# Two conditioned blocks on one core: the written order of all parts replaced by another

## The chip, the cores and the metric

The kernel runs on one core of one Trainium2 chip. What counts is the device time of one execution in microseconds, the median over runs. The kernel before took 772.68, 778.1 and 779.45 us in its three runs, so its median is 778.1 us.

## The reference, cut to what matters

There are 16 batches of 256 tokens with 256 features. Each goes through two blocks. The first (L0) is attention and a two-layer MLP of width 1024, both scaled, shifted and gated by rows that come from `cond`. The second (L1) has ternary weights and activations rounded to integers, a linear recurrence along the tokens in place of attention, and an MLP with a gate; its six modulation rows come from a chain of six layers on the vector `c`.

```python
cond = jnp.concatenate([t, c], axis=-1) @ Wc + bc                    # L0
a1, g1, be1, a2, g2, be2 = jnp.split(cond[:, None, :], 6, axis=-1)
h = _layernorm(x, ln1_g, ln1_b) * (1.0 + g1) + be1
Q, K, V = h @ Wq + bq, h @ Wk + bk, h @ Wv + bv
x = x + a1 * (softmax(Q @ K.T / sqrt(dim)) @ V)
h = _layernorm(x, ln2_g, ln2_b) * (1.0 + g2) + be2
x = x + a2 * gelu(gelu(h @ W1 + b1) @ W2 + b2)

h = _bitlinear(silu(c), wa0, na0)                                    # L1: the conditioning chain
h = _hgrn_mlp(h, wa1, na1, wa2, na2)
h = _rmsnorm(_bitlinear(h, wa3, na3, ba3), wr, 1e-06)
s_msa, sc_msa, g_msa, s_mlp, sc_mlp, g_mlp = split(_bitlinear(h, wa4, na4, ba4), 6)
mx = _layernorm(x) * (1 + sc_msa) + s_msa                            # L1: per batch
f = sigmoid(_bitlinear(mx, wf, nf))
i = silu(_bitlinear(mx, wi, ni)) * (1 - f)
o = _hgrn_scan(i, f)                                                 # h[t] = f[t] h[t-1] + i[t]
o = _rmsnorm(o, gn, 1e-05) * silu(_bitlinear(mx, wg, ng))
x = x + g_msa * _bitlinear(o, wo, no_)
mlp_in = _layernorm(x) * (1 + sc_mlp) + s_mlp
x = x + g_mlp * _hgrn_mlp(mlp_in, wm1, nm1, wm2, nm2)
```

`_bitlinear` normalises its input, rounds it to integers by the row's largest magnitude, and multiplies with weights rounded to -1, 0 and 1 by the mean of their magnitudes. `_hgrn_mlp` computes `silu(gate) * y` between two such layers.

## The kernel before

The work is cut by hand into small parts: one part is what one engine does for one step of one batch, for instance `z_u0:14` (GpSimd multiplies the first half of the hidden rows of batch 14 by a weight) or `am_u:14` (VectorE takes the largest magnitudes of both halves). One table, `ORDER` (lines 6 to 169), holds all 2351 parts as `name:batch`. Every engine walks the whole table and issues the parts that are its own (`run_pipeline`, line 200, called by each engine at line 484). An engine's instructions run in the order in which they were issued; between engines there are semaphores. So the table alone decides which part of which batch an engine does next, and a part that waits holds up all that its engine has behind it.

```python
for entry in order.split():
    name, _, i = entry.partition(":")
    if name in parts:
        parts[name](Batch(int(i or 0)))
```

In the long middle of the table the same sequence comes back for each batch with the numbers raised by one. Several batches are in work at once: while batch b is in the attention of L0, the first half of L1 works on about b-3 and its MLP on about b-4. Eight buffers for x3 lie between the two blocks (`RING`); most other buffers exist once or twice, and a part waits until the buffer's last reader is through.

The names that the prediction uses, with the lines of the kernel before:

- L0 on PE: `up0` to `up3` and `down0`, `down1` (L1554, L1563), scores and values (L1495, L1502), float transposes (L1482). On ACT: `exp` (L835), `g0` to `g3` (L852), `gelu2` (L861).
- The conditioning chain, layer n: `adaN_z` (VectorE multiplies and takes the largest magnitude, L1369 and L1370), `adaN_sq` (ACT sums squares, L796), `adaN_r` (POOL), `adaN_q` (VectorE rounds, L1379 to L1384), `adaN_T` (PE transposes, L1711), `adaN_qT` (VectorE copies, L1397), `adaN_mm` (PE, L1729 and L1730; for the last layer the twelve parts `ada5_b0` to `ada5_b11`, L1744 and L1745), `adaN_y` (VectorE scales the result, L1405, L1412, L1390). Between them the weights are made ternary: `abs_*` sums magnitudes (ACT L764, VectorE L1288), `sumK` and `meanK` follow (PE L1682, VectorE L1301), `tern_*` rounds (VectorE L1324 to L1339).
- SP loads the weights (`load_g0` to `load_g3`, `load_wm1`, L503), the twelve row blocks of wa4 (`load_a0` to `load_a11`, L539; five of them a second time, `load_b7` to `load_b11`, L545), stores the six modulation rows (`store_rows1`, L554) and loads them back for each batch, spread over 128 partitions (`load_rows1`, the first three rows, L576; `load_rows2`, the last three, L581). `mx_a` (VectorE, L1012) is the first part of L1 in a batch and waits for them.
- L1, first half: `z_i`, `z_f`, `z_g` (POOL, L701), `am_i`, `am_f`, `am_g` (VectorE, L1032), `scales_ifg` (VectorE, writes `qa_dx` at L1044), rounding and gates on ACT (L913, L889), `scan` (VectorE, L1161), `gate_o` (VectorE, L1181), `x4` (POOL, L724).
- L1, MLP: `ln4_moments`, `ln4_rstd`, `my_a`, `my_b` (VectorE and POOL), `z_m` (POOL, L729), `quant_m` (writes `qm_dx` at L1044), `qTm_mm` (PE, L1474), `gates` and `val` (PE, L1638), `u0` to `u3` (VectorE, L1212), `z_u0`, `z_u1` (POOL, L734), `u_rstd` (POOL), `am_u` and `quant_u` (VectorE, L1032 and L1060), `qT_u0` to `qT_u3` (PE, L1653), `y_mm` (PE, L1502), `gate_u`, `x5`, `store`.

## Time and profile before

| | |
|---|---|
| runs | 779.45, 778.1, 772.68 us |
| median | 778.1 us |
| profiled execution, first to last instruction (span) | 771.0 us |
| PE, matmuls busy | 650.5 us (84%) |
| PEld, weight loads busy | 511.3 us (66%) |
| DVE (VectorE) busy | 584.7 us (76%) |
| ACT (ScalarE) busy | 556.5 us (72%) |
| POOL (GpSimd) busy | 433.2 us (56%) |
| granted clock of TensorE, mean | 0.931 of full speed |
| HBM read and written | 55.4 MB |

The span comes from one profiled execution. Its own time, counted as the runs count it, isn't shown; the runs lie 1.7 to 8.4 us above the span.

How to read the rows below. A row of busy time by stretch has the start and end of the stretch and its length in us, then for PE, PEld, DVE, ACT and POOL the busy us with the number of instructions in brackets, then the granted clock of TensorE, the busy share of the DMA engines and GB/s. A row of the chain or of a timeline starts with the time and the duration in us; what stands in square brackets at its end is the idle time before it and what ended it. A row of waits has the line that waited, what it waited for, the us in all, the number of times and the longest. A row of a group has the line, the engine, the operation, what it writes and reads, the count, the busy us and the mean ns of one instruction.

### The profile page before, as it was taken

The page shows a single profiled execution, that of the slowest core. Times are in us where ns is not written, and L with a number is a line of the kernel's source. Part 1 is how long each engine was busy: PE and PEld are TensorE (multiplying, and loading weights), DVE is VectorE, ACT ScalarE, POOL GpSimd, SP SyncE. Part 2 cuts the span into 40 slices and gives each one's busy share as a digit, 9 for nine tenths or more (in the row PEclk, how much of TensorE's full clock was granted, in tenths as well). Part 3 has the DMA queues.
Part 4 walks back from the last instruction along what each step waited for, and adds up shares of the span by engine and source line. Part 5 has one row for each costly group of instructions (what it writes and reads, how often), then busy time and mean ns, then how long its engine had stood idle before and what let it go on. Part 6 is the DMA issues. An engine that isn't in the chain of part 4 may idle for free.

```text
span 771.0 us, 12750 instructions
## 1 busy us (share of the span) xinstructions
PE 650.5 (84%) x3682; PEld 511.3 (66%) x3709; DVE 584.7 (76%) x1429; ACT 556.5 (72%) x1200; POOL 433.2 (56%) x646
## 2 busy tenths in 40 slices
...
DMA packets 19476, 56.18 MB, mean 73 GB/s; under 512 B 2976, under 2 KB 3808, under 8 KB 18640
## 3 DMA queue, kind: packets, MB, share of 16 engines
...
q10 hardware_dynamic: 288, 0.52, 0.2%
q14 instruction: 37, 0.30, 0.1%
...
## 4 chain that ended last, share of the span: by engine, by line
PE 67%; DVE 8%; issue 8%; ACT 7%; POOL 7%; DMA 2%; SPq 0%; POOLq 0%; ACTq 0%; DVEq 0%
PE bank L1502 16%; PE bank L1554 13%; PE bank L1563 12%; PE bank L1495 8%; PE bank L1482 5%; PE bank L1638 4%; PE bank L1693 3%; PE bank L1474 2%; POOL arena L701 2%; DVE arena L1161 2%; PE bank L1653 2%; POOL arena L734 2%; ACT arena L764 1%; PE bank L1744 1%; PE bank L1745 1%
## 5 line engine op out<-in xcount | busy, mean ns | idle before, releaser
L1554 PE MATMUL bank<-arena,w 128*128 128x256 f32 x512 | 124.5, 389 | 0.9 <-ACT arena L852 0.6
L1563 PE MATMUL bank<-arena,w 128*128 128x256 f32 x512 | 116.8, 381 | 3.7 <-ACT arena L852 3.7
L1554 PEld LDWEIGHTS bank<-arena,w 128*128 128x128 f32 x512 | 96.9, 194 | 18.4 <-issue 1.7
L1563 PEld LDWEIGHTS bank<-arena,w 128*128 128x128 f32 x512 | 95.0, 190 | 16.6 <-ACT arena L852 4.6
L701 POOL TENSOR_TENSOR arena<-arena,rows 128x512 f32<-128x512 f32 x48 | 60.8, 1268 | 48.4 <-DVE arena L1022 48.2
L1482 PE MATMUL bank<-ident,arena 128*128 128x128 f32 x448 | 68.8, 287 | 14.5 <-ACT arena L835 3.3
L734 POOL TENSOR_TENSOR arena<-arena,rows 128x1024 f32<-128x1024 f32 x32 | 75.3, 2355 | 7.2 <-ACT arena L934 7.2
L661 POOL TENSOR_TENSOR ln_ve<-ln_mv,eps_ln 128x2 f32<-128x2 f32 x32 | 6.3, 197 | 126.3 <-DVE ln_mv L1004 126.3
L1638 PE MATMUL bank<-tern_wm,arena 128*128 128x512 bf16 x229 | 64.3, 383 | 15.0 <-DVE arena L1212 9.3
L1482 PEld LDWEIGHTS bank<-ident,arena 128*128 128x128 f32 x448 | 53.0, 147 | 29.4 <-DVE arena L1161 9.2
L1502 PE MATMUL bank<-arena 128*128 128x256 f32 x256 | 65.0, 399 | 4.8 <-ACT arena L845 4.8
L852 ACT ACTIVATE arena<-bank,b 128x256 f32<-128x256 f32 x128 | 51.5, 465 | 20.8 <-PE bank L1554 20.7
L926 ACT ACTIVATE arena<-bank,qm_dq 128x512 f32<-128x512 f32 x64 | 44.1, 689 | 26.5 <-PE bank L1638 25.2
L913 ACT ACTIVATE arena<-arena,round_col,qa_qs 128x256 f32<-128x256 f32 x96 | 50.2, 590 | 12.3 <-DVE qa_qs L1053 11.9
L1502 PEld LDWEIGHTS bank<-arena 128*128 128x128 f32 x256 | 49.6, 199 | 12.5 <-ACT arena L845 5.7
L999 DVE BATCH_NORM_STATS2 ln_st<-arena 128x6 f32<-128x256 f32 x128 | 47.8, 415 | 13.2 <-DMA arena<-x_dram 8.4
L1212 DVE SCALAR_TENSOR_TENSOR arena<-bank,qm_dq,arena 128x512 f32<-128x512 f32 x64 | 47.3, 740 | 13.8 <-issue 8.3
L869 ACT ACTIVATE arena<-arena 128x256 bf16<-128x256 f32 x96 | 39.0, 413 | 20.7 <-DVE arena L1022 14.0
L817 ACT ACTIVATE arena<-bank,mod_shift,mod_scale 128x256 f32<-128x256 f32 x64 | 32.7, 569 | 29.0 <-PE bank L1482 29.0
L1638 PEld LDWEIGHTS bank<-tern_wm,arena 128*128 128x128 bf16 x256 | 22.7, 98 | 40.5 <-issue 23.5
L1653 PE MATMUL bank<-identh,arena 128*128 128x128 f16 x256 | 22.4, 239 | 29.3 <-DVE arena L1060 27.7
L1474 PE MATMUL bank<-identh,arena 128*128 128x128 f16 x320 | 31.4, 231 | 18.6 <-ACT arena L913 10.3
...
## 6 DMA issues: line engine op xcount, KB each, us to landing
...
```

The costliest lines, as they stand in the source:

```text
L701: gp.tensor_tensor(z3[j], mx, over_tokens(nrow[("ni", "nf", "ng")[j]]), ALU.mult).then_inc(s["z3_ready"], 1)
L734: gp.tensor_tensor(u[:, k, :], u[:, k, :], nrow["nm2"], ALU.mult).then_inc(s["u2_ready"], 1)
L852: last = sc.activation(g[:, 2 * q + m, :], bank[3 - q % 2][:, m * S:(m + 1) * S], ACT.Gelu, bias=b1[:, 2 * q + m:2 * q + m + 1])
L913: last = sc.activation(z3[j][:, h, :], z3[j][:, h, :], ACT.Identity, bias=round_col[:, 0:1], scale=QN["a"]["qs"][:, j, h:h + 1])
L999: last = ve.bn_stats(st[:, j, :], src[:, j, :])
L1212: ve.scalar_tensor_tensor(out=u[:, k // 2, (k % 2) * 512:(k % 2 + 1) * 512], in0=bank[6][:, :], scalar=QN["m"]["dq"][:, 0, k // 2:k // 2 + ...
L1482: last = te.transpose(out[:, a * 256 + b_ * P:a * 256 + (b_ + 1) * P], src[:, b_, a * P:(a + 1) * P], ident_[:, :])
L1495: last = te.matmul(bank[bk_][:, m * S:(m + 1) * S], w[:, k, m * P:(m + 1) * P], x[:, k, :], start=k == 0, stop=k == C - 1)
L1502: last = te.matmul(bank[bk_][:, j * D:(j + 1) * D], xT[:, k, j * P:(j + 1) * P], w[:, k, :], start=k == 0, stop=k == K - 1)
L1554: last = te.matmul(bank[3 - q % 2][:, m * S:(m + 1) * S], w1[:, k, (2 * q + m) * P:(2 * q + m + 1) * P], h2T[:, k, :], start=k == 0, stop= ...
L1563: last = te.matmul(bank[3][:, c * S:(c + 1) * S], w2[:, k, c * P:(c + 1) * P], g[:, k, :], start=k == 0, stop=k == HC - 1)
L1638: last = te.matmul(bank[bk_][:, :], qTm[:, k, q // 2 * P:(q // 2 + 1) * P], tern["wm1"][:, k, col:col + 512], start=k == 0, stop=k == C - 1)
```

## The change

The table `ORDER` is replaced by another. It holds the same 2351 parts, each once. In its sequence VectorE's steps that use the SBUF port it shares with GpSimd are kept apart from GpSimd's long steps. In its middle it no longer repeats the same sequence for each batch. No part computes anything else than before, and no buffer is added. Three loads wait for their store in the first two batches, where before only the first batch did, or none:

```diff
 ORDER = """
-probT_mm:1 ada2_y ada3_z vec6 abs_a3 gate2:0 back:0 x3:0 ada3_sq probT:1 ada3_r ln3_moments:0 av_mm:1 ada3_q ln3_rstd:0 x2:1
...
+load_a7 exp:1 vec5 ada2_y probT_mm:1 ada3_z ada3_sq down1:0 abs_a2 ada3_r ada3_q ln1_norm:2 load_a9 load_x:3 probT:1 load_a3
...
             def load_rows0(b):
...
-                if b.i == 0:
+                if b.i < 2:
                     sp.wait_ge(s["rows0_stored"], 16)
...
             def load_rows1(b):
-                if b.i == 0:
+                if b.i < 2:
                     sp.wait_ge(s["rows1_stored"], 16)
...
             def load_rows2(b):
                 wait(sp, s["t2_ready"], b.back(2))
+                if b.i < 2:
+                    sp.wait_ge(s["rows1_stored"], 16)
```

The lines of the changed kernel stand two to four lower in number than those of the kernel before.

Three places follow as the engines meet them. The first is PE's queue in layer 2 of the conditioning chain, before. L1563 are the two down parts of batch 0, L1711 is `ada2_T`, L1729 and L1730 begin `ada2_mm`.

```order
L1502 MATMUL bank0<-arena0 128x256 x4
L1563 MATMUL bank3<-arena0,w2 128x256 x8
L1711 MATMUL bank5<-identb,arena1 128x16 x7
L1563 MATMUL bank3<-arena0,w2 128x256 x8
L1729 MATMUL bank6<-arena1 16x256
L1730 MATMUL bank6<-tern_wm2,arena1 16x256
```

The same queue in the changed kernel, from the last pairs of `ada2_mm` (L1727, L1728) on; L1561 are the down parts.

```order
L1727 MATMUL bank6<-arena1 16x256
L1728 MATMUL bank6<-tern_wm2,arena1 16x256
L1727 MATMUL bank6<-arena1 16x256
L1728 MATMUL bank6<-tern_wm2,arena1 16x256
L1561 MATMUL bank3<-arena0,w2 128x256 x8
L1480 MATMUL bank1<-ident,arena0 128x128 x4
L1561 MATMUL bank3<-arena0,w2 128x256 x8
L1709 MATMUL bank5<-identb,arena1 128x16 x2
```

Both down parts have moved behind `ada2_T` and `ada2_mm`, which stand directly one after the other now.

The second place is SP's queue behind the store of the modulation rows, before: L554 stores them, L576 is `load_rows1`, L581 `load_rows2`, L568 and L560 are loads of L0.

```order
L554 DMA rows1_d<-rows1_out 16x1536
L576 DMA arena1<-rows1_d 128x768
L560 DMA arena0<-x_dram 128x512
L576 DMA arena1<-rows1_d 128x768
L568 DMA arena0<-rows0_d 128x512
L560 DMA arena0<-x_dram 128x512
L581 DMA arena1<-rows1_d 128x768
```

The same place in the changed kernel (L551 stores, L572 is `load_rows1`, L579 `load_rows2`, L565 is `load_rows0`).

```order
L551 DMA rows1_d<-rows1_out 16x1536
L579 DMA arena1<-rows1_d 128x768
L565 DMA arena0<-rows0_d 128x512
L572 DMA arena1<-rows1_d 128x768
L565 DMA arena0<-rows0_d 128x512
L572 DMA arena1<-rows1_d 128x768
L557 DMA arena0<-x_dram 128x512 x2
L572 DMA arena1<-rows1_d 128x768
```

`load_rows2:0` and `load_rows0:3` now stand ahead of `load_rows1:0`.

The third place is POOL's queue when batches 14 and 15 are all that is left, before: L734 are `z_u0:14` and `z_u1:14`, L724 is `x4:15`, L647 and L649 are `ln4_rstd:15`, L673 to L682 are `u_rstd:14`.

```order
L734 TENSOR_TENSOR arena1<-arena1,rows 128x1024
L724 TENSOR_TENSOR arena1<-arena1,arena0 128x512
L734 TENSOR_TENSOR arena1<-arena1,rows 128x1024
L647 TENSOR_TENSOR ln4_ve<-ln4_mv,eps_ln34 128x2
L649 TENSOR_TENSOR ln4_rstd<-ln4_ve,neg_half 128x2
L673 TENSOR_TENSOR qu_ve<-qu_ss,eps_H 128x2
L675 TENSOR_TENSOR qu_r<-qu_ve,neg_half 128x2
L682 TENSOR_TENSOR qu_fl<-qu_ve,qu_r 128x2
```

The same place in the changed kernel, with L732 for `z_u0:14` and `z_u1:14`.

```order
L732 TENSOR_TENSOR arena1<-arena1,rows 128x1024 x2
L722 TENSOR_TENSOR arena1<-arena1,arena0 128x512
L671 TENSOR_TENSOR qu_ve<-qu_ss,eps_H 128x2
L673 TENSOR_TENSOR qu_r<-qu_ve,neg_half 128x2
L680 TENSOR_TENSOR qu_fl<-qu_ve,qu_r 128x2
L645 TENSOR_TENSOR ln4_ve<-ln4_mv,eps_ln34 128x2
L647 TENSOR_TENSOR ln4_rstd<-ln4_ve,neg_half 128x2
```

`x4:15` (L722) has moved behind both halves, and `u_rstd:14` stands ahead of `ln4_rstd:15`. VectorE's queue follows suit: `am_u:14` stood behind `my_b:15` and stands ahead of `ln4_moments:15` now.

## Rows read from the trace of the kernel before

**Rows 1.** Busy time by stretch: PE, PEld, DVE, ACT, POOL, clock, DMA.
```profile
0.00:172.00 172.00, 138.48 (x634) 105.34 (x635) 105.29 (x227) 81.91 (x146) 27.06 (x72) 0.94 0.52 194
172.00:264.00 92.00, 64.45 (x352) 49.25 (x353) 63.75 (x169) 59.98 (x140) 53.68 (x86) 0.85 0.11 37
264.00:646.00 382.00, 379.49 (x2325) 314.74 (x2345) 333.03 (x857) 354.44 (x780) 282.59 (x403) 1.00 0.13 43
646.00:771.00 125.00, 68.10 (x378) 41.99 (x380) 82.65 (x179) 60.12 (x136) 69.91 (x87) 0.76 0.07 24
```

**Rows 2.** Chain that ended last: start us, us, engine, line.
```profile
279.12 3.51 PE bank L1563 x16
...
631.16 3.51 PE bank L1563 x16
```

**Rows 3.** Waits of PE: 264 to 646, 172 to 264, 646 to 771 us.
```profile
PE bank L1482 <- ACT arena L889: 0.3, 1, 0.3
...
PE bank L1502 <- ACT arena L889: 7.7, 2, 5.4
...
PE bank L1653 <- DVE arena L1060: 25.3, 3, 10.9
```

**Rows 4.** Groups of L1044: 172 to 264, 264 to 646 (two), to 771.
```profile
L1044 DVE SCALAR_TENSOR_TENSOR qa_dx<-qa_am,qa_fl 128x6 f32<-128x6 f32 x3 | 0.8, 273 | 0.1
...
L1044 DVE SCALAR_TENSOR_TENSOR qa_dx<-qa_am,qa_fl 128x6 f32<-128x6 f32 x11 | 10.7, 968 | 0.4
...
L1044 DVE SCALAR_TENSOR_TENSOR qm_dx<-qm_am,qm_fl 128x2 f32<-128x2 f32 x11 | 1.7, 151 | 0.0
...
L1044 DVE SCALAR_TENSOR_TENSOR qa_dx<-qa_am,qa_fl 128x6 f32<-128x6 f32 x2 | 3.1, 1575 | 0.1
```

**Rows 5.** Timeline of DVE, 60 to 111 us: the conditioning chain.
```profile
64.84 4.41 DVE L1288 TENSOR_REDUCE absum<-arena 128x1 f32<-128x4096 f32 x1
69.17 1.25 DVE L1412 SCALAR_TENSOR_TENSOR arena<-bank,qa_dq,arena 16x448 f32<-16x448 f32 x2
...
72.05 1.07 DVE L1370 TENSOR_REDUCE qa_am<-arena 16x1 f32<-16x896 f32 x1
...
87.91 0.47 DVE L1405 TENSOR_SCALAR arena<-bank,qa_dq 16x256 f32<-16x256 f32 x1 [3.61 <-PE bank L1730]
```

**Rows 6.** Timeline of PE, 64 to 110 us.
```profile
78.72 3.62 PE L1563 MATMUL bank<-arena,w 128*128 128x256 f32 x16
...
82.53 3.72 PE L1563 MATMUL bank<-arena,w 128*128 128x256 f32 x16
```

**Rows 7.** Timeline of ACT, 64 to 104 us.
```profile
66.25 1.14 ACT L803 ACTIVATE arena<-bank,qa_dq 16x448 f32<-16x448 f32 x2 [1.25 <-PE bank L1730]
...
75.08 0.93 ACT L796 ACTIVATE arena<-arena 16x896 bf16<-16x896 f32 x1
```

**Rows 8.** Timelines of PE and DVE, 155 to 172 us.
```profile
157.78 1.99 PE L1554 MATMUL bank<-arena,w 128*128 128x256 f32 x8
...
162.50 0.15 DVE L1390 TENSOR_TENSOR qa_dq<-qa_dx,wmean 16x1 f32<-16x1 f32 x1 [3.01 <-PE bank L1745]
```

**Rows 9.** Timelines of SP and DVE, 160 to 173 us.
```profile
167.52 0.33 SPq L576 DMA_DIRECT2D arena<-rows_d  x1
167.94 0.38 SPq L560 DMA_DIRECT2D arena<-x_dram  x1
...
171.11 0.88 DVE L1012 SCALAR_TENSOR_TENSOR arena<-arena,ln_mv 128x256 f32<-128x256 f32 x2 [2.34 <-DMA arena<-rows_d]
```

**Rows 10.** Timelines of POOL, DVE and PE, 720 to 746 us.
```profile
725.92 1.26 POOL L724 TENSOR_TENSOR arena<-arena 128x512 f32<-128x512 f32 x1 [0.61 <-DVE arena L1181]
727.14 2.34 POOL L734 TENSOR_TENSOR arena<-arena,rows 128x1024 f32<-128x1024 f32 x1
...
731.55 2.28 DVE L1032 TENSOR_REDUCE qu_am<-arena 128x2 f32<-128x2048 f32 x1
...
744.08 0.81 PE L1638 MATMUL bank<-tern_wm,arena 128*128 128x512 bf16 x3 [1.28 <-DVE arena L1181]
```

More of the change, by code:

```diff
@@ new lines @@
+round_i:5 u3:3 load_rows1:6 x4:4 round_f:5 qT_i:5 ln1_moments:9 up3:6 int_i:5 z_u0:3 ln4_moments:4 sq_u1:3 score_max:7 v_mm:7
+g2:6 g3:6 z_u1:3 qT_f:5 down0:6 int_f:5 my_a:4 exp:7 ln4_rstd:4 round_g:5 v:7 my_b:4 qT_g:5 am_u:3 yi:5 z_m:4 int_g:5
+probT_mm:7 sq_m:4 yf:5 down1:6 u_rstd:3 m_rstd:4 quant_u:3 si:5 probT:7 th:5 qT_u0:3 forget:5 qT_u1:3 int_u0:3 yg:5 int_u1:3
+fT_mm:5 am_m:4 qT_u2:3 qT_u3:3 av_mm:7 int_u3:3 gelu2:6 quant_m:4 int_u2:3 gate2:6 qTm_mm:4 y_mm:3 row_sums:7 x2:7 sg:5
+ln2_moments:7 xb:8 xn1T:8 int_m:4 gate_u:3 back:6 hT:8 sgg:5 load_x:10 ipT_mm:5 x3:6 load_rows2:5 gates0:4 fT:5 q_mm:8
```

308 lines of the change are left out of this document (150 added, 158 removed).

## The prediction

> **What bounds the kernel now.** I read the windows of busy time first, then the chain that ended last, the waits of PE by stretch, and last the timelines of the fill and the drain. The windows part the span into four stretches [rows 1]. From 264 to 646 us PE is busy 379.49 of 382.00 us at the full granted clock, so at most 382.00 - 379.49 = 2.5 us can be won there while PE does the same work. The chain says the same: the same piece of PE returns at 279.12 and, ten batches on, at 631.16 [rows 2], a period of (631.16 - 279.12) / 10 = 35.2 us, and in that stretch PE's only wait is 0.3 us [rows 3]. ACT (354.44) and VectorE (333.03) have 28 and 49 us of slack. Outside it the picture turns: PE is busy 64.45 of 92 us from 172 to 264 and 68.10 of 125 us from 646 to the end [rows 1], and it waits for ACT and VectorE: 7.7 us at one line in the first, 25.3 us at one line in the second [rows 3]. The first 172 us are a chain of small steps (conditioning rows through six ternary layers) to which batches 0 to 2 are only filler. So the order can win time in the fill, the ramp and the drain; in the steady stretch it can win next to nothing and can lose.
>
> **The change part by part.** All sums go against the profiled execution's span of 771.0 us. The median of the three runs is 778.1, 7.1 above it, so the predicted time is 778.1 plus the sum. No instruction is added that computes; the same parts are walked in another sequence.
>
> *The port waits, which the change is about.* One step shows them: the 128x6 VectorE step qa_dx takes 968 ns on average in the steady stretch, 273 in the ramp, 1575 in the drain, while qm_dx, the same operation on 128x2, takes 151 [rows 4]. If every one were to fall to 151, that is 11 x 0.82 = 9.0 us in the steady stretch, but there VectorE is not the bound [rows 1], and its step lies beside PE work: I count 0 of it. In the ramp it is 3 x 0.12 = 0.4 us, counted as -0.4. In the drain the two long ones (2 x 1.42 = 2.8 us) stand beside three batches' work in POOL's queue; I leave them to a rival. The Trainium skill ("SBUF — State Buffer", section "Who interferes with whom") says that VectorE and GpSimd share one pair of ports under an exclusive lock, so that whoever issues first blocks the other for its whole instruction. The trace agrees in size: the waits stay under the 2.34 us of POOL's longest step [rows 10]. By that rule the two long waits of the drain are whole steps lost, and the sum would be -9.4 - 2.8 = -12.2 instead of -9.4 us.
>
> *Fill, layer 2 of the conditioning chain.* PE had down0:0 (3.62 us) ahead of ada2_T and down1:0 (3.72) ahead of ada2_mm [rows 6]; in the new order both stand behind. That takes up to 3.62 + 3.72 = 7.3 us out of the chain; the other end is 0, if PE were still held by the up matmuls ahead. I take -7.3, because the up parts also move forward. ACT's ada2_sq began at 75.08 [rows 7], though its input was written by 72.05 + 1.07 = 73.1 [rows 5]: other sums of absolute values stood ahead. The new order has it directly behind g1: -2.0. The sum of |wm1|, 4.41 us of VectorE, stood ahead of ada1_y [rows 5] and now stands ahead of ada2_y. Out of the first place it gives back 69.17 - (66.25 + 1.14) = 1.8 us [rows 5, 7]; into the second I charge it whole, 4.41, net +2.6 (the other end is 4.41 less the 1.7 us that ada2_mm takes beside it, net +0.9). ada2_y stood at 87.91 [rows 5].
>
> *Fill, its start.* SP now loads wi to wo, 1.05 MB, second. At the fill's 194 GB/s [rows 1] that is 5.4 us if everything behind it were late by it, and 0 if the conditioning matmuls hide it; ln1_moments:1 and the sum of |wa1| now stand ahead of cond_f0 on VectorE, too. I take +1.5, nearer the lower end, because the same load no longer stands before the first wa4 rows later on.
>
> *Fill, its end.* PE had up1:2 (1.99 us) in the midst of the last ada5 matmuls, and VectorE waited 3.01 us for them before ada5_y [rows 8]. Now up1:2 stands five ada5 parts earlier, so PE works the rows off as they come; kT:3 and v:3, which VectorE did before, are behind. I take the whole wait, -3.0 (the other end, 0, if PE then lags by the same up1:2). Behind the store of the rows, SP issued the rows of batch 0 first (167.52), the next transfer at 167.94, and mx_a:0 began at 171.11 [rows 9]. Now two transfers stand ahead of it: load_rows2:0 and load_rows0:3. The bounds are two issues, 2 x 0.42 = 0.85 us, and a whole transfer, 171.11 - 167.52 = 3.6 us; I take the middle, +2.2, since one of the two is as large as the one waited for. All of VectorE's and ACT's first batch of the second block is queued behind mx_a:0.
> Fill: -7.3 - 2.0 + 2.6 + 1.5 - 3.0 + 2.2 = -6.0 us.
>
> *Drain.* POOL did z_u0:14, x4:15, z_u1:14. x4:15 waited 0.61 us and took 1.26 [rows 10], and z_u1:14 stood behind it. On VectorE my_b:15 stood ahead of am_u:14, which so began at 731.55, while z_u1:14 was over at 727.14 + 2.34 = 729.48 [rows 10]. In the new order z_u1:14 can be over at 729.48 - 1.87 = 727.6 and am_u:14 begins there, 3.9 us earlier. Of that x4:15 takes 1.26 back, because u_rstd:14 now stands behind it, and batch 15's own chain (x4, ln4, my_b) is put behind batch 14's: it begins 1.26 us or more later. What decides is when gates0:15 begin on PE, 744.08 before [rows 10]. Between 0 and -3.9 I take the middle, -1.9. The same pattern stands at batch 13, with my_b:14 ahead of am_u:13, in a stretch in which PE has more other work: -1.6. Drain: -3.5 us, bounds 0 and -7.8.
>
> *Steady stretch.* The old order repeats itself every batch, the new one doesn't. At a few places it leaves PE little work between a step and its answer (av_mm:4 directly behind probT_mm:4). I charge +0.5 us in all; its bounds are -2.5 (all of PE's idle time) and the rival of loss below. The three DMA waits in the code hold transfers of batches 0 and 1 alone, behind stores that they already followed: 0.
>
> Sum: -6.0 - 0.4 - 3.5 + 0.5 = -9.4 us. The span goes to 761.6 and the time to 778.1 - 9.4 = 768.7 us.
>
> **The rivals.** *More than that (B).* The fill's charges stay hidden (-7.3 - 2.0 - 3.0 + 1.5 = -10.8), the drain gives its lower bound (-7.8) and the 2.8 us of port waits in it, and PE loses no wait in between: 778.1 - 21.4 = 757 us. For it: PE idles 57 us in the drain. Against it: the order of batch 15 is paid for with batch 14's.
>
> *It buys nothing (C).* What ends the fill might be another path: the wa4 rows that come through SP, ACT's sums and VectorE's ternary steps, of which the new order moves only the start. Then the gains of layer 2 vanish in it, and the drain trades one batch's chain for the other's: 778 us.
>
> *The other side (D): PE begins to wait in the steady stretch.* Queues are in order; ACT is busy 354.44 of 382 there, 93%, VectorE 87% [rows 1], so a part that stands too early in ACT's queue holds all behind it and soon PE. The place is the change from one batch's attention to another's MLP (exp, probT, round, gates in one ACT queue). At 2 us of wait for each of the 382 / 35.2 = 10.8 periods it costs 21.6 us: 778.1 + 21.6 - 9.4 = 790 us. It cancels the gain at 9.4 / 10.8 = 0.9 us for a period and makes the kernel slower by over 1% at about 1.6. For it: the new order has no period, so that one bad place can't be excluded by another's example. Against it: buffers for three batches lie between the stages, and PE's wait was 0.3 us.
>
> *PE is not the bound (E).* By rows it would look so if the busy PE had hidden slack: then the stretch would run at ACT's pace, 354.44 in place of 382, -27.6 us, and with the other terms 778.1 - 27.6 - 9.4 = 741 us. Against it: each period holds the same matmuls, end on start, without a wait [rows 2, 3]. The Trainium skill ("Perfetto Trace Analysis", section "Identifying the Most-Contended Engine") bears on it: matmul busy time is no measure of how near TensorE is to its limit, the share of weight loads is. That share is 314.74 / 382.00 = 82% [rows 1], below ACT's 93%; by that rule ACT would be the one to relieve. The trace, with PE waiting 0.3 us in 382, speaks against it.
>
> **How the numbers follow.** Forecast 0.50, around 768.7, its own range 762 to 775; B 0.17; C 0.15; D 0.15; E 0.03. One per cent, 7.8 us, is about what a measurement of this kernel can tell from no change (its three runs lie 6.8 us apart). Faster by over that means under 770.3: 0.31 of the forecast, B and E whole, 0.03 of C: 0.54. Slower means over 785.9: D whole and 0.01 of C: 0.16. The rest, 0.30, is within. The range runs from 752 (below B, above E) to 786 (leaving most of D out), in which I expect 8 of 10.
>
> **What would show it.** Right: mx_a:0 begins near 165 instead of 171.11; ada2_mm stands ahead of the first down matmuls; ada5_y no longer waits 3 us; PE's waits in the steady stretch stay under 3 us and the period at 35.2; am_u:14 follows z_u1:14 at once. qa_dx should fall well under 968 ns without moving the period. Wrong: a period over 36 us or waits of PE for ACT in the middle (D); mx_a:0 at 171 or later with a longer wait of SP or ACT in the fill (C); gates0:15 no nearer to the end than before.

## The result and the profile after

The changed kernel took 745.63 us (median of 743.11 to 747.3), the kernel before 776.43 us in the same comparison. The ratio is 0.961, with a 95% interval of 0.957 to 0.966: 3.9% faster. The profiled span went from 771.0 to 741.2 us, by 29.8 us. Forecast were 9.4 us and 768.7 us, with a range that ended at 752. The sign was right and the size was missed by a factor of three.

The windows of the changed kernel are cut at the ends of the same steps in both kernels: `mx_a:0` (the first batch enters L1), `y_mm:0` (it leaves PE's last step) and `y_mm:11`. The columns are those of [rows 1].

```profile
0.00:157.80 157.80, 134.75 (x634) 104.84 (x635) 103.66 (x225) 82.83 (x146) 30.77 (x71) 0.98 0.59 216
157.80:231.20 73.40, 54.75 (x311) 41.44 (x311) 57.58 (x154) 53.63 (x125) 49.81 (x76) 0.91 0.10 32
231.20:625.30 394.10, 385.98 (x2359) 319.50 (x2380) 336.43 (x872) 359.57 (x793) 287.31 (x414) 1.00 0.13 41
625.30:741.00 115.70, 67.00 (x385) 42.47 (x386) 80.85 (x180) 60.56 (x138) 70.01 (x87) 0.78 0.10 31
```

The same cuts in the kernel before, for comparison:

```profile
0.00:172.00 172.00, 138.48 (x634) 105.34 (x635) 105.29 (x227) 81.91 (x146) 27.06 (x72) 0.94 0.52 194
172.00:258.00 86.00, 59.05 (x322) 45.12 (x322) 58.03 (x154) 55.81 (x129) 48.36 (x78) 0.84 0.10 33
258.00:645.30 387.30, 384.40 (x2351) 318.35 (x2371) 338.04 (x870) 357.91 (x789) 287.22 (x409) 1.00 0.14 44
645.30:771.00 125.70, 68.59 (x380) 42.51 (x384) 83.35 (x180) 60.82 (x138) 70.61 (x89) 0.76 0.07 24
```

So the fill is 14.2 us shorter, the ramp 12.6, the drain 9.8 (to the span's end at 741.2), and the steady stretch, in which PE is the bound, 6.8 us longer: -14.2 - 12.6 - 9.8 + 6.8 = -29.8 us. In the ramp PE is busy 54.75 instead of 59.05 us with nearly the same matmuls (311 against 322 records), at a mean granted clock of 0.91 instead of 0.84: PE was idle for 18.7 us there instead of 27.0, and more of its work ran at the upper of the clock's two levels (1.2 and 2.4 GHz). The 4.3 us less of busy time are a third of the ramp's gain at most.

What became of the port waits, VectorE steps that last longer beside GpSimd's long ones (968 ns on average, and 165 when those were cut short in `s_zu` below): `qa_dx` in the ramp, the steady stretch and the drain of the changed kernel, against [rows 4]. The first number behind the bar is busy us, the second mean ns.

```profile
L1042 DVE SCALAR_TENSOR_TENSOR qa_dx<-qa_am,qa_fl 128x6 f32<-128x6 f32 x3 | 1.7, 576 | 0.1
...
L1042 DVE SCALAR_TENSOR_TENSOR qa_dx<-qa_am,qa_fl 128x6 f32<-128x6 f32 x11 | 4.2, 379 | 0.2
...
L1042 DVE SCALAR_TENSOR_TENSOR qa_dx<-qa_am,qa_fl 128x6 f32<-128x6 f32 x2 | 1.0, 499 | 0.0
```

For this step the change does what it says in the steady stretch (379 ns against 968) and in the drain (499 against 1575), and the opposite in the ramp (576 against 273). The step behind it, `qa_dq`, moves the other way. In the ramp and the steady stretch, before (L1052) and after (L1050):

```profile
L1052 DVE TENSOR_TENSOR qa_dq<-qa_dx,qa_rw 128x6 f32<-128x6 f32 x3 | 2.6, 867 | 0.1
L1050 DVE TENSOR_TENSOR qa_dq<-qa_dx,qa_rw 128x6 f32<-128x6 f32 x3 | 0.5, 166 | 0.1
...
L1052 DVE TENSOR_TENSOR qa_dq<-qa_dx,qa_rw 128x6 f32<-128x6 f32 x11 | 1.8, 167 | 0.4
L1050 DVE TENSOR_TENSOR qa_dq<-qa_dx,qa_rw 128x6 f32<-128x6 f32 x11 | 5.0, 452 | 0.4
```

The two steps together fell from 3.4 to 2.2 us in the ramp, from 12.5 to 9.2 in the steady stretch and from 3.4 to 2.4 in the drain. The stage in which the change removed most of the waits became slower, and in the ramp and the drain the gain is some ten times what these waits gave back.

VectorE's timeline of the fill, against [rows 5] and, in the last two rows, [rows 8] and [rows 9]:

```profile
64.92 1.26 DVE L1410 SCALAR_TENSOR_TENSOR arena<-bank,qa_dq,arena 16x448 f32<-16x448 f32 x2
...
73.97 4.41 DVE L1286 TENSOR_REDUCE absum<-arena 128x1 f32<-128x4096 f32 x1
78.29 0.46 DVE L1403 TENSOR_SCALAR arena<-bank,qa_dq 16x256 f32<-16x256 f32 x1
...
146.40 0.15 DVE L1388 TENSOR_TENSOR qa_dq<-qa_dx,wmean 16x1 f32<-16x1 f32 x1 [1.55 <-PE bank L1743]
...
156.90 0.88 DVE L1010 SCALAR_TENSOR_TENSOR arena<-arena,ln_mv 128x256 f32<-128x256 f32 x2 [2.50 <-DMA arena<-rows_d]
```

And PE's, against [rows 6]: `ada2_T` and the two down parts.

```profile
72.56 0.33 PE L1709 MATMUL bank<-identb,arena 16*128 16x16 bf16 x7
...
74.95 3.72 PE L1561 MATMUL bank<-arena,w 128*128 128x256 f32 x16
78.94 3.62 PE L1561 MATMUL bank<-arena,w 128*128 128x256 f32 x16
```

`ada1_y` begins at 64.92 (69.17 before), `ada2_y` at 78.29 (87.91), `ada5_y` at 146.40 (162.50), `mx_a:0` at 156.90 (171.11). The chain gains at each of the first three marks and gives 1.9 back at the loads.

The drain, timelines of POOL, VectorE and PE, against [rows 10]:

```profile
697.17 4.68 POOL L732 TENSOR_TENSOR arena<-arena,rows 128x1024 f32<-128x1024 f32 x2 [1.12 <-ACT arena L932]
701.79 1.27 POOL L722 TENSOR_TENSOR arena<-arena 128x512 f32<-128x512 f32 x1
...
701.88 2.29 DVE L1030 TENSOR_REDUCE qu_am<-arena 128x2 f32<-128x2048 f32 x1 [1.41 <-POOL arena L732]
...
715.17 0.81 PE L1636 MATMUL bank<-tern_wm,arena 128*128 128x512 bf16 x3 [1.05 <-DVE arena L1179]
```

`am_u:14` now follows `z_u1:14` (over at 697.17 + 4.68 = 701.85) at once. From `z_u1:14`'s end to `gates0:15` it is 13.3 us, against 744.08 - 729.48 = 14.6 before.

### The profile page after: what moved, and what is told of

Its sections match the earlier page's. It is cut to its first block, busy times and chain, and to the rows that moved or that the text cites. A ratio compares the mean times of both kernels' runs of the same rounds, so it can differ in the third digit from the quotient of the medians.

```text
span 741.2 us, 12753 instructions
## 1 busy us (share of the span) xinstructions
PE 642.5 (87%) x3684; PEld 508.3 (69%) x3709; DVE 578.5 (78%) x1429; ACT 556.6 (75%) x1200; POOL 437.9 (59%) x646
## 4 chain that ended last, share of the span: by engine, by line
PE 63%; DVE 10%; issue 8%; POOL 7%; ACT 5%; DMA 4%; SPq 1%; POOLq 0%; DVEq 0%; ACTq 0%
PE bank L1500 15%; PE bank L1552 12%; PE bank L1561 10%; PE bank L1493 7%; PE bank L1480 6%; PE bank L1636 6%; PE bank L1691 3%; DMA arena<-rows_d 2%; POOL arena L732 2%; PE bank L1651 2%; PE bank L1472 2%; POOL arena L699 2%; ACT arena L762 1%; ACT arena L911 1%; DMA arena<-Wc_dram 1%
## 5 line engine op out<-in xcount | busy, mean ns | idle before, releaser
L1552 PE MATMUL bank<-arena,w 128*128 128x256 f32 x512 | 122.4, 386 | 0.4 <-ACT arena L850 0.4
L1561 PE MATMUL bank<-arena,w 128*128 128x256 f32 x512 | 116.3, 381 | 2.0 <-ACT arena L850 1.9
L1561 PEld LDWEIGHTS bank<-arena,w 128*128 128x128 f32 x512 | 95.5, 190 | 15.2 <-ACT arena L850 2.9
L732 POOL TENSOR_TENSOR arena<-arena,rows 128x1024 f32<-128x1024 f32 x32 | 75.3, 2360 | 15.8 <-ACT arena L932 15.7
L1500 PE MATMUL bank<-arena 128*128 128x256 f32 x256 | 61.7, 384 | 4.5 <-ACT arena L843 3.0
L1500 PEld LDWEIGHTS bank<-arena 128*128 128x128 f32 x256 | 47.1, 190 | 12.1 <-ACT arena L843 3.8
L1472 PE MATMUL bank<-identh,arena 128*128 128x128 f16 x320 | 30.5, 227 | 16.2 <-ACT arena L911 7.9
L902 ACT ACTIVATE arena<-arena,ln_shift,ln_rstd 128x256 f32<-128x256 f32 x64 | 34.8, 601 | 12.6 <-POOL ln_shift L664 12.6
L887 ACT ACTIVATE arena<-bank,qa_dq 128x256 f32<-128x256 f32 x96 | 39.6, 474 | 5.1 <-PE bank L1500 4.8
```

The lines of the kernel that those rows point to most:

```text
L732: gp.tensor_tensor(u[:, k, :], u[:, k, :], nrow["nm2"], ALU.mult).then_inc(s["u2_ready"], 1)
L1500: last = te.matmul(bank[bk_][:, j * D:(j + 1) * D], xT[:, k, j * P:(j + 1) * P], w[:, k, :], start=k == 0, stop=k == K - 1)
L1552: last = te.matmul(bank[3 - q % 2][:, m * S:(m + 1) * S], w1[:, k, (2 * q + m) * P:(2 * q + m + 1) * P], h2T[:, k, :], start=k == 0, stop= ...
L1561: last = te.matmul(bank[3][:, c * S:(c + 1) * S], w2[:, k, c * P:(c + 1) * P], g[:, k, :], start=k == 0, stop=k == HC - 1)
```

## The experiments

In the kernels named as spliced, `take(order, last)` stands for the parts of an order up to `last`, less those that already stand; their other code is the changed kernel's. Each kernel was timed against the kernel before on the same chip. The table gives the length of each stage in us in one profiled execution of each kernel, cut as above at the ends of `mx_a:0`, `y_mm:0` and `y_mm:11`. The old fill itself varied between 171.9 and 174.6 us (once 178.8), so the other columns tell more than the span.

| kernel | fill | ramp | steady | drain | span | ratio, 95% interval |
|---|---|---|---|---|---|---|
| before | 172.0 | 86.0 | 387.3 | 125.7 | 771.0 | 1 |
| changed | 157.8 | 73.4 | 394.1 | 115.9 | 741.2 | 0.961 (0.957 to 0.966) |
| s_fill | 159.1 | 84.8 | 387.3 | 125.4 | 756.6 | 0.978 (0.972 to 0.983) |
| s_ramp | 171.9 | 72.3 | 389.6 | 125.6 | 759.4 | 0.986 (0.982 to 0.991) |
| s_mid | 174.3 | 86.0 | 393.9 | 125.7 | 779.9 | 1.009 (1.006 to 1.013) |
| s_drain | 174.1 | 86.1 | 387.3 | 116.2 | 763.7 | 0.991 (0.987 to 0.994) |
| s_port | 172.4 | 86.0 | 387.3 | 125.5 | 771.2 | 1.000 (0.998 to 1.003) |
| s_zu | 172.0 | 84.9 | 387.2 | 117.1 | 761.2 | 0.989 (0.984 to 0.995) |
| s_ufirst | 172.5 | 89.4 | 392.4 | 130.8 | 785.1 | 1.017 (1.014 to 1.021) |
| s_ada2 | 172.1 | 86.1 | 387.2 | 125.8 | 771.2 | 0.998 (0.996 to 1.000) |
| s_start | 174.0 | 86.1 | 387.2 | 125.7 | 773.0 | 0.997 (0.995 to 1.000) |
| s_ada3 | 172.8 | 86.0 | 387.3 | 125.7 | 771.8 | 1.001 (0.999 to 1.003) |
| s_fill3 | 160.1 | 85.4 | 387.2 | 125.5 | 758.2 | 0.983 (0.979 to 0.988) |
| s_fill4 | 160.1 | 85.5 | 387.3 | 125.5 | 758.4 | 0.982 (0.978 to 0.986) |
| s_ramp_a | 178.8 | 82.7 | 387.2 | 125.2 | 774.0 | 0.999 (0.995 to 1.002) |
| s_ramp_b | 173.2 | 79.4 | 389.8 | 125.4 | 767.8 | 0.995 (0.993 to 0.998) |
| s_drain2 | 174.6 | 85.9 | 387.3 | 121.1 | 768.9 | 0.996 (0.993 to 0.999) |
| s_best | 154.9 | 72.6 | 389.5 | 115.8 | 732.8 | 0.953 (0.949 to 0.957) |
| s_after | 157.2 | 72.9 | 394.6 | 116.2 | 740.9 | 0.959 (0.955 to 0.963) |
| s_best2 | 154.7 | 72.7 | 390.8 | 115.5 | 733.7 | 0.949 (0.946 to 0.953) |

### One stage of the new order at a time

```diff
-ORDER = old
+ORDER = take(new, before mx_a:0) + take(old, all)                            # s_fill
+ORDER = take(old, before mx_a:0) + take(new, y_mm:0) + take(old, all)        # s_ramp
+ORDER = take(old, y_mm:0) + take(new, y_mm:11) + take(old, all)              # s_mid
+ORDER = take(old, y_mm:11) + take(new, all)                                  # s_drain
```

> The changed order up to the first part of L1 (everything ahead of mx_a:0), then the old order for all parts that are left. Theory 1 (each stage of the order has a length of its own, and the lengths add: fill -14.2, ramp -12.6, steady +6.8, drain -9.8 us): mx_a:0 near 157, the stages behind it as before, the span 771.0 - 14.2 = 757 us. Theory 2 (the gain is the port waits that are gone): the fill holds next to none of them, so the span stays within 3 us of 771. Theory 3 (a later stage swallows what an earlier one wins): mx_a:0 early, but the span only 0 to 7 us shorter.

> The old order up to mx_a:0, the changed order from there to y_mm:0 (the first batch through L1), the old order for the rest. Theory 1: from the end of mx_a:0 and mx_b:0 to the end of y_mm:0 some 73 to 76 us in place of 86, the span near 771.0 - 12.6 = 758 us. Theory 2: the port waits of this stage are no fewer in the changed order (VectorE's qa_dx 576 ns there against 273), so no gain or a small loss, 770 to 773. Theory 3: y_mm:0 early, but the span above 764.

> The old order up to y_mm:0, the changed order to y_mm:11, the old order for the rest: the steady stretch alone is the new one. Theory 1: PE waits more there, the stretch goes from 387 to 394 us and the span to some 778 us. Theory 2: qa_dx falls from 968 to about 380 ns and the stretch gets shorter, by up to 6.5 us: 765 to 771.

> The old order up to y_mm:11, the changed order for the rest. Theory 1: from y_mm:11 to the end 116 us in place of 125.7, the span near 761 us. Theory 2: the drain's port waits on VectorE are some 5 us fewer, so 765 to 769. Theory 3: the drain is the last stage, nothing can swallow it; as theory 1.

Theory 1 holds in all four. The stage that is new has the length of the changed kernel and the stages behind it keep the old one: fill -12.9, ramp -13.7 (2.3 of it given back in the next stage, at the seam), steady +6.6, drain -9.5. Neither the port waits (theory 2) nor a later stage that swallows the gain (theory 3) fits: `s_mid` is slower although its waits fell as in the changed kernel (`qa_dx` and `qa_dq` together 6.8 us against 12.5 before). In the ramp theory 2 looked at `qa_dx` alone; both steps gave back 1.2 us there, a tenth of the gain. The `qa_dx` and the steady stretch of `s_mid`:

```profile
L1043 DVE SCALAR_TENSOR_TENSOR qa_dx<-qa_am,qa_fl 128x6 f32<-128x6 f32 x11 | 3.9, 352 | 0.2
```

```profile
260.30:654.20 393.90, 386.75 (x2373) 319.00 (x2372) 336.58 (x870) 358.54 (x790) 286.36 (x411) 1.00 0.14 43
```

PE is idle 7.2 us there, 2.9 before (1.6 in `s_zu` below, which has the old order and as many records of matmuls as `s_mid`; in the trace of the kernel before 22 fewer were kept). Of PE's waits there the four above 0.2 us, with the us in all, the times and the longest, are all for VectorE:

```profile
PE bank L1473 <- DVE arena L1059: 2.0, 1, 2.0
PE bank L1652 <- DVE arena L1059: 1.7, 1, 1.7
PE bank L1481 <- DVE arena L1078: 1.6, 1, 1.6
PE bank L1637 <- DVE arena L1180: 1.1, 1, 1.1
```

Each is a single wait in one of eleven batches: bad places of an order that doesn't repeat. In the changed kernel itself the three longest are these; in all, 4.9 us there are for VectorE and 1.6 for ACT.

```profile
PE bank L1480 <- DVE arena L1077: 1.6, 1, 1.6
PE bank L1651 <- DVE arena L1058: 1.5, 1, 1.5
PE bank L1561 <- ACT arena L850: 0.9, 1, 0.9
```

### Taking the port waits away

```diff
 # s_port
-ve.scalar_tensor_tensor(out=dx, in0=am, scalar=1/127, in1=fl, op0=mult, op1=max)
+ve.tensor_scalar(dx seen as (t, j), am seen as (t, j), 1/127, 1e-12, mult, max)
-ve.tensor_tensor(dq, dx, rw, mult)
+ve.tensor_scalar(dq seen as (t, j), dx seen as (t, j), 1.0, None, mult)
 # s_zu
-gp.tensor_tensor(u[:, k, :], u[:, k, :], nm2, mult)
+gp.tensor_tensor(u[:, k, 0:64], u[:, k, 0:64], nm2[:, 0:64], mult)
```

> The old order, untouched. In scales_ifg the two steps with two SBUF inputs, qa_dx and qa_dq, are replaced by steps with one input on the same number of values; left out are the floor of the scale and the factor that undoes the normalisation. Theory 1 (port waits on VectorE are covered by PE's work in the steady stretch): VectorE's busy time falls by 8 to 13 us if the waits don't move to its next step, the span by 0 to 3 us, all of it in the drain. Theory 2 (port waits are what the change won): a span at least 10 us shorter.

> The old order; z_u0 and z_u1 work on 64 of their 1024 columns, so GpSimd's longest steps are gone (left out is the weight of the other 960 columns). Theory 1 (in the steady stretch PE sets the time): qa_dx falls well under 968 ns and GpSimd's busy time by some 65 us, and y_mm:0 to y_mm:11 stays at 387 us within 1; ramp and drain, whose chain goes through z_u, get shorter by 2 to 5 us each, the span 761 to 767 us. Theory 2 (the port waits of the steady stretch cost time): that stretch gets shorter by over 4 us as well, the span under 760.

`s_port` failed to take the waits away: a step with a single SBUF input waits as long as one with two, 986 ns in the steady stretch. So its equal time says nothing about what waits cost. `s_zu` did it from the other side. The row of `s_port`, then three of `s_zu`: GpSimd's shortened step, `qa_dx`, and the steady stretch.

```profile
L1045 DVE TENSOR_SCALAR qa_dx<-qa_am 128x6 f32<-128x6 f32 x11 | 10.9, 986 | 0.4
```

```profile
L734 POOL TENSOR_TENSOR arena<-arena,rows 128x64 f32<-128x64 f32 x22 | 7.1, 324 | 0.0
L1044 DVE SCALAR_TENSOR_TENSOR qa_dx<-qa_am,qa_fl 128x6 f32<-128x6 f32 x11 | 1.8, 165 | 0.4
```

```profile
256.90:644.10 387.20, 385.62 (x2372) 318.20 (x2370) 328.36 (x870) 357.01 (x789) 247.53 (x409) 1.00 0.14 44
```

`qa_dx` falls from 968 to 165 ns, so it was GpSimd's `z_u` that held it. VectorE loses 338.04 - 328.36 = 9.7 us of busy time in that stretch and GpSimd 39.7, and the stretch stays at 387.2 us. In the steady stretch of the old order the port waits cost nothing. The ramp gets 1.1 us shorter and the drain 8.6. In the drain GpSimd's own shorter steps on the path may be all of it; the two can't be told apart there. The ramp is taken up below (The halves of the ramp).

### The pattern that the prediction priced in the drain

```diff
 # s_drain2
+ORDER = take(old, y_mm:13) + take(new, all)
 # s_ufirst, for b in 0, 1, 13, 14 (one place shown)
-z_u1:b ... ln4_moments:b+1 ... u_rstd:b ... my_b:b+1 ... am_u:b ... quant_u:b ... qTm_mm:b+1 y_mm:b
+z_u1:b am_u:b u_rstd:b quant_u:b ... ln4_moments:b+1 ... my_b:b+1 ... y_mm:b qTm_mm:b+1
```

> The old order up to y_mm:13, the changed order for what is left (batches 14 and 15). This is the pattern that the prediction priced at -1.9 us for batch 14: z_u1:14 ahead of x4:15, am_u:14 ahead of ln4 and my of batch 15, y_mm:14 ahead of qTm_mm:15. By the stages of the changed order's drain: y_mm:13 to y_mm:14 26.1 us in place of 29.5 and to y_mm:15 22.0 in place of 23.5, -4.9 together, the span 765 to 767 us. Rival (it wins only where batches 12 and 13 went ahead in the new order): under 2 us, 769 to 772.

> The old order with one pattern changed, for batches 0, 1, 13 and 14 only: am_u, u_rstd and quant_u of the batch stand directly behind its z_u1, ahead of ln4 and my of the next batch, and its y_mm stands ahead of the next batch's qTm_mm. Theory 1, with this pattern as its main cause in ramp and drain: y_mm:0 5 to 8 us earlier, the drain 4 to 8 us shorter, the span 758 to 763 us. Rival (the gain of ramp and drain lies in all of the order, not in this pattern): under 4 us in all, 767 to 772, because the next batch's chain pays for it.

`s_drain2` brings 4.6 us in its stage (121.1 against 125.7; `y_mm:13` to `y_mm:14` 26.0 us in place of 29.6). It takes all of the new order behind `y_mm:13`, so it doesn't show the pattern by itself. `s_ufirst`, which I took for the same pattern, loses 14 us: 3.4 in the ramp, 5.1 in the steady stretch, 5.1 in the drain. The difference is what stands between: the new order gives VectorE other work while GpSimd multiplies (at batch 0 `ln4_moments:1`, `v:4` and `my_a:1`), and at batch 14 it puts `z_u1` ahead of `x4`. In `s_ufirst` `am_u:0` stands directly behind `z_u1:0`, and VectorE's timeline shows the wait with work queued behind it:

```profile
244.37 2.29 DVE L1031 TENSOR_REDUCE qu_am<-arena 128x2 f32<-128x2048 f32 x1 [2.32 <-POOL arena L733]
```

What makes `y_mm:0` late is seen on PE: L1481 is `probT_mm:4`, which waits for VectorE's `v:4` (L1078), and L1652 is `qT_u0:0` and `qT_u1:0`, queued behind it.

```profile
250.30 1.08 PE L1481 MATMUL bank<-ident,arena 128*128 128x128 f32 x4 [6.07 <-DVE arena L1078]
...
252.88 1.06 PE L1652 MATMUL bank<-identh,arena 128*128 128x128 f16 x8
```

`v:4` stands behind the parts that were moved ahead. So `quant_u:0` was over 1.6 us earlier than before (248.6 against 250.3), and `qT_u0:0` began 2.6 us later (252.88 against 250.33). `am_m:1` (255.22) is late too, 5.0 us behind its place before, and from `y_mm:0` to `y_mm:1` it is 40.1 us in place of 35.2. The rival of that run (the next batch's chain pays) was right in kind and too mild in size, and PE's queue pays as well.

### The fill in pieces

```diff
 # s_start, s_fill3, s_fill4
+ORDER = take(new, ada1_y | ada3_y | mean4) + take(old, all)
 # s_ada2
-down0:0 ... ada2_T down1:0 ada2_qT ... ada2_mm gelu2:0
+ada2_T ada2_qT ... ada2_mm down0:0 down1:0 gelu2:0
 # s_ada3: as s_ada2, and
-gelu2:0 ... gate2:0 back:0 x3:0 ... ln3_moments:0 ... ada3_q ln3_rstd:0 ... ada3_T ... ada3_y
+ada3_q ... ada3_T gelu2:0 ... ada3_y gate2:0 back:0 x3:0 ln3_moments:0 ln3_rstd:0
```

> The old order with one edit: down0:0 and down1:0 stand behind ada2_mm. Theory 1 (layer 2 of the conditioning chain carries the fill): ada2_y 5 to 7 us earlier, mx_a:0 as much, the span 764 to 766 us. Rival (the wa4 rows through SP and ACT end the fill, whatever layer 2 does): ada2_y earlier, mx_a:0 within 2 us of 171, the span within 3 us of 771.

> The changed order up to ada1_y (second layer of the conditioning chain), then the old order for all that is left. In the changed kernel ada1_mm ends at 62.1 us against 66.2 before. Chain theory (the conditioning chain hands every gain on): ada1_mm 4 us earlier, mx_a:0 3 to 5 us earlier, the span 766 to 768 us. Rival (a gain at the start is lost at a later step of the fill that waits for something else): ada1_mm 4 us earlier, mx_a:0 within 1.5 us of 171, the span 769 to 773.

> The old order; down0:0 and down1:0 stand behind ada2_mm, gelu2:0 behind ada3_T, and gate2:0, back:0, x3:0, ln3_moments:0 and ln3_rstd:0 behind ada3_y. Before it, with the two down parts moved alone, ada2_y came 3.6 us earlier and ada3_mm ended where it did. Chain theory (the parts that wait for the down parts held VectorE in front of ada3_q): ada3_y, tern_wm1 and mx_a:0 each 3 to 5 us earlier, the span 766 to 768 us. Rival (the wa4 rows through SP and ACT end the fill): ada3_y earlier, mx_a:0 within 1.5 us of 171, the span 769 to 773.

> The changed order up to ada3_y (four layers of the conditioning chain), then the old order. In the changed kernel ada3_y ends 9.6 us earlier than before. Chain theory (once ada3_y is early, the rest of the fill follows it): mx_a:0 8 to 10 us earlier, the span 761 to 764 us. Rival (the old order behind ada3_y loses it at tern_wm1 and at the wa4 rows behind it): mx_a:0 within 3 us of 172, the span 768 to 773.

> The changed order up to mean4 (all sums of the wa4 rows), then the old order, which has up1:2 in the midst of the last ada5 matmuls and load_rows1:0 first behind the store. In the changed kernel mean4 ends 14.2 us earlier. By the prediction's terms for the end of the fill (-3.0 for up1:2, +2.2 for the order of the loads), which this kernel takes back: mx_a:0 14.2 - 0.8 = 13.4 us earlier, ada5_y 11 us earlier, the span 757 to 759 us. Rival (the ternary rows behind mean4 need the new order as well): mx_a:0 under 10 us earlier, the span above 761.

The times in us at which steps of the chain end, from the trace's semaphores:

| end of | before | changed | s_start | s_ada2 | s_ada3 | s_fill3 | s_fill4 | s_fill |
|---|---|---|---|---|---|---|---|---|
| ada1_mm | 66.2 | 62.1 | 62.3 | 66.4 | 67.0 | 60.6 | 60.3 | 62.6 |
| ada2_y | 88.4 | 78.8 | 88.7 | 84.8 | 85.5 | 77.3 | 76.9 | 79.3 |
| ada3_y | 100.9 | 91.3 | 102.9 | 101.0 | 99.5 | 89.8 | 89.5 | 91.8 |
| tern_wm1 | 110.6 | 97.4 | 112.5 | 110.7 | 113.9 | 101.4 | 95.6 | 97.9 |
| last ada5 matmul | 162.5 | 146.4 | 164.5 | 162.6 | 162.9 | 150.4 | 150.3 | 147.8 |
| mx_a:0 | 172.0 | 157.8 | 174.0 | 172.1 | 172.8 | 160.1 | 160.1 | 159.1 |

An early start alone is lost in layer 2, where PE still has the down parts ahead of `ada2_T` and `ada2_mm`: in `s_start` they stand at 79.01 and 82.82, the places of [rows 6], although layer 1 was 4 us early. Without the down parts `ada2_y` is 3.6 us early and loses it one layer on. VectorE's timeline of `s_ada2`: L1110 is `gate2:0`, which waits through `gelu2:0` for the down parts, and L1378 is `ada3_q`, queued behind it.

```profile
90.05 0.62 DVE L1110 TENSOR_SCALAR arena<-arena,cond 128x256 f32<-128x256 f32 x2 [4.26 <-ACT arena L860]
...
93.10 0.12 DVE L1378 TENSOR_TENSOR qa_ar<-qa_am,qa_r 16x1 f32<-16x1 f32 x1
```

With those parts put behind `ada3_y` too, `s_ada3` loses it at `tern_wm1`, which now has them ahead of it. Only with the start and layers 2 and 3 laid out together does it stay: `s_fill3` has 11.9 us of it at `mx_a:0`, and the old order behind `ada3_y` hands it on. `s_fill4`, which has the new order up to `mean4`, ends the fill where `s_fill3` does, so its expected -13.4 was missed by 1.5. The new order behind `mean4`, in which up1:2 is one of several moves, brings 150.3 - 147.8 = 2.5 us more between `s_fill4` and `s_fill`, or 4.8 counted from the end of `ada1_mm`, which came 2.4 us later in `s_fill` although the order up to there is the same in both. The order of the loads takes 1.5 of it back.

### The halves of the ramp

```diff
+ORDER = take(old, before mx_a:0) + take(new, x4:0) + take(old, all)          # s_ramp_a
+ORDER = take(old, x4:0) + take(new, y_mm:0) + take(old, all)                 # s_ramp_b
```

> The old order up to mx_a:0, the changed order to x4:0, then the old order. The second half alone brought 6.6 us at y_mm:0. If the halves add: x4:0 1.5 us earlier and y_mm:0 5 to 7 us earlier, because batches 1 and 2 have begun sooner; the span 764 to 767 us. Rival (the first half brings only what is seen at x4:0, and the whole is more than its halves): y_mm:0 0 to 2.5 us earlier, the span 768 to 772.

> The old order up to x4:0 (the attention half of L1 in batch 0), the changed order from there to y_mm:0, then the old order. The changed kernel wins 1.5 us of its ramp up to x4:0 and 11 behind it. If the second half wins by its own order: mx_a:0 to y_mm:0 some 75 to 77 us in place of 86, the span 760 to 763 us. Rival (what counts is that batches 1 and 2 start early in the first half): a gain under 5 us, the span 766 to 771.

The halves bring 3.3 and 6.6 us in the ramp, 9.9 together, against 13.7 for the whole. Both expectations were too high, and neither rival holds either: part of the gain seems to need both halves. The time of `s_ramp_a` (0.995 to 1.002) shows no gain clear of noise; its shorter ramp is that of one profiled execution.

Where the gain lies can be read in the last part. From the end of `z_u1:0` to the end of `y_mm:0` it is 14.5 us before (243.59 to 258.05) and 9.3 after (221.85 to 231.17), 5.1 of the 12.6 us. POOL and VectorE before, with `z_u1:0`, `qa_dq` and `am_u:0`, then `am_u:0` after:

```profile
241.25 2.34 POOL L734 TENSOR_TENSOR arena<-arena,rows 128x1024 f32<-128x1024 f32 x1
...
236.82 2.27 DVE L1052 TENSOR_TENSOR qa_dq<-qa_dx,qa_rw 128x6 f32<-128x6 f32 x1
...
245.90 2.28 DVE L1032 TENSOR_REDUCE qu_am<-arena 128x2 f32<-128x2048 f32 x1
```

```profile
222.45 2.27 DVE L1030 TENSOR_REDUCE qu_am<-arena 128x2 f32<-128x2048 f32 x1
```

Before, `am_u:0` began 2.3 us behind `z_u1:0`, after 0.6. It did not wait for GpSimd: VectorE came to it only then, having stood some 2 us in `qa_dq`, which waited out `z_u0:0`, and having `my_b:1` and other parts ahead of it. Here a port wait did count. In `s_zu`, where the wait is gone, `am_u:0` began 1.8 us earlier, as all of VectorE's queue behind the wait did, and not 3.9 us, by which `z_u1:0` ended earlier:

```profile
237.03 0.24 DVE L1052 TENSOR_TENSOR qa_dq<-qa_dx,qa_rw 128x6 f32<-128x6 f32 x1
...
244.07 2.28 DVE L1032 TENSOR_REDUCE qu_am<-arena 128x2 f32<-128x2048 f32 x1
```

At `y_mm:0` 1.1 us of it is left, so this port wait was worth that at most. The other 3.3 us lie between the end of `quant_u:0` and the end of `y_mm:0`, 7.8 us before and 4.5 after. PE before, then after: eight f32 matmuls of `av_mm:4` stood between the two halves of `qT_u`, and they stand ahead of both now.

```profile
251.15 3.59 PE L1502 MATMUL bank<-arena 128*128 128x256 f32 x8
254.58 0.61 PE L1653 MATMUL bank<-identh,arena 128*128 128x128 f16 x8
```

```profile
223.75 1.99 PE L1500 MATMUL bank<-arena 128*128 128x256 f32 x8 [0.81 <-ACT arena L843]
```

They took 3.59 us before, where the granted clock was 0.54 of full speed from 240 to 250 us and 0.72 from 250 to 258, and 1.99 after, where it was 1.00 from 215 to 225. No run moves `av_mm:4` alone, so that its place is the cause is read from the trace. Which queues make up the 7.5 us of the ramp's gain ahead of this stays open.

### A version that beats both

```diff
+ORDER = take(new, y_mm:0) + take(old, y_mm:11) + take(new, all)              # s_best
+ORDER = take(new, y_mm:1) + take(old, y_mm:10) + take(new, all)              # s_best2
```

> The changed order up to y_mm:0, the old periodic order to y_mm:11, the changed order for the rest. Theory 1: the stretch from y_mm:0 to y_mm:11 is 387 us again in place of 394, the rest as in the changed kernel: a span of 771.0 - 14.2 - 12.6 - 9.8 = 734 us, faster than both kernels. Theory 2: the port waits come back, 741 us or more. Theory 3: the seams between the two orders cost what the steady stretch gives, 739 to 743.

> The changed kernel once more, as a measure for the next run: y_mm:0 to y_mm:11 394 us, a ratio near 0.961.

> The changed order up to y_mm:1, the old periodic order to y_mm:10, the changed order for the rest: the seams lie one batch further in than in s_best. If the steady stretch of the changed order costs 5 to 7 us and the seam 2: y_mm:0 to y_mm:11 388 to 390 us, 4 to 6 us less than the run before it, a ratio of 0.953 to 0.956. If the stretch costs nothing that counts: the same ratio as the run before it.

With the old periodic order back in the middle the steady stretch is 389.5 us (387.3 and 2.2 for the seam), and the kernel takes 735.86 us. The steady stretch of `s_best`:

```profile
227.50:617.00 389.50, 385.36 (x2358) 318.92 (x2378) 339.90 (x875) 359.10 (x790) 287.79 (x412) 1.00 0.13 43
```

On one chip `s_best2` has a ratio of 0.949 (0.946 to 0.953) and the changed kernel 0.959 (0.955 to 0.963): the intervals don't meet. Some 2.5 us of the difference in the profiled spans is the fill, which came out shorter in both spliced kernels (154.9 and 154.7 against 157.8 and 157.2); why isn't shown, since their fill is the changed kernel's.

## Why the prediction missed

**What bounds the kernel** was read rightly. The steady stretch could only lose, and it lost; fill, ramp and drain won. The rival E would have made that stretch 27.6 us shorter, and no run shows that. `s_zu` took 39.7 us from GpSimd and 9.7 from VectorE there and changed nothing, but it left ACT's work as it was. What speaks for PE is that its idle time in `s_mid` grew from 2.9 to 7.2 us and the stretch with it. By the rule of the Trainium skill that the prediction drew on ("Perfetto Trace Analysis", section "Identifying the Most-Contended Engine") the share of weight loads, 82%, put PE behind ACT; that section names the share of the peak rate beside it, which was not worked out. PE's waits of 0.6 us in 387.3 speak against ACT, but no run relieved ACT.

**The ramp, counted as -0.4, was -12.6: the step that failed most.** [rows 1] showed PE idle for 27.5 of the 92 us there. The prediction priced only the port waits of that stage and took its order as given, although it had just said that "the order can win time in the fill, the ramp and the drain". The runs showed in its place a gain by order, -13.7 with the ramp's order alone (`s_ramp`): 1.7 us at `am_u:0` (the port wait in `qa_dq`, and the pattern that it had priced in the drain), 3.3 at `av_mm:4` on PE, the rest not traced. Where that pattern was tried with the rest of the old order (`s_ufirst`), it lost. A bound from the idle time, 0 to -27, would have held the result.

**The fill, -6.0, was -14.2.** Its start, +1.5, had the wrong sign: `ada1_mm` ended 4.1 us earlier. VectorE came to the end of its ternary steps at the same time in both kernels, near 64.9, so `ada1_y` gained the 4.3 us of the sum of |wm1|, which no longer stood behind them; 1.8 of that had been forecast, and the early start let the other 2.5 count. Layer 2 was -5.4 (from 4.3 to 9.6 us early), against -7.3 - 2.0 + 4.4 = -4.9: right. Charging the sum with 4.41 was too much; `ada2_y` waited 3.3 us behind the end of `ada2_mm` for it.

The fill's tail, -3.0, was -2.8: from the end of the last ternary step to the last ada5 matmul it is 4.4 us before and 1.5 after. The size was right in part by luck, as half of it is VectorE's wait (3.01 to 1.55, not to 0) and half its two steps kT:3 and v:3, which moved. The order of the loads, +2.2, was +1.9. Another 3.6 us came that no term named, between `ada3_y` and `tern_wm1`. There VectorE had waited for PE at `kT:2`, `v:2` and `score_max:2` before:

```profile
102.70 0.88 DVE L1071 TENSOR_SCALAR arena<-bank,bk 128x256 f32<-128x256 f32 x2 [1.07 <-PE bank L1495]
104.43 0.69 DVE L1079 TENSOR_TENSOR arena<-bank,arena 128x512 f32<-128x512 f32 x1 [0.85 <-PE bank L1502]
106.16 0.69 DVE L1084 TENSOR_REDUCE smax<-bank 128x2 f32<-128x512 f32 x1 [1.03 <-PE bank L1502]
```

In the changed order the last two stand behind `tern_wm1`, and VectorE waits for nothing between `ada3_y` and it. The terms held only because the new order lays all of it out together: alone, the largest of them (`s_ada2`) brought nothing, for the reason that rival C named in general (another path ends it) and the trace shows in particular (`gate2:0` ahead of `ada3_q`).

**The drain, -3.5 with bounds to -7.8, was -9.8.** The marks fit the mechanism and the terms were short. Counted from the end of `y_mm:13`, `am_u:14` began 4.3 us earlier (3.9 forecast) and `gates0:15` 3.5, of which the prediction had taken about half, -1.9. Batch 13, priced at -1.6, was -1.9 from `y_mm:12` to `y_mm:13` (-1.1 in `s_drain`); batches 12 (-3.5) and 15 (-0.9) weren't counted.

**The steady stretch, +0.5, was +6.8.** Rival D named the mechanism, PE's waits at single places of an order without a period, though it looked to ACT's queue for them, and most of them are for VectorE (4.9 us against 1.6 for ACT). They cost 0.6 us for a period, under the 0.9 at which it would have eaten the gain that was forecast. By the prediction's own sign, waits of PE under 3 us and a period of 35.2, this term failed: PE waited 7.1 us, and from one `y_mm` to the next it was 34.5 to 37.4 us.

**The port waits** were rightly counted as nothing in the steady stretch: in `s_zu` they went and its length stayed. Counting them as 0.4 in the ramp looked at `qa_dx` alone and overlooked `qa_dq`, which waited 2 us in one place; `s_zu` shows 1.1 us for it at most.
